# The opening of a six-layer kernel: order of the first loads, of the semaphore credits and of the constants' preparation

## The chip, the core and the metric

The kernel runs on one core of a Trainium2 chip, in one launch. The metric is the device time of one execution in microseconds (us); the median of several runs is what counts.

## What is computed (the reference, cut)

The input x is 16 sequences of 64 tokens of 256 numbers; ctx_1024 is a second sequence of 256 tokens for each of the 16. Six layers run one after the other, each added to x:

```python
x = x + _L0_xattn_ref(_layernorm(x), ctx_1024, ctx_1024, group_prob, mask, ...)   # 16 heads, 64 queries x 256 keys
x = x + _L0_attn_ref(_layernorm(x), ...)
x = x + _L0_ffn_ref(_layernorm(x), ...)          # 8 experts, weighted by how often each is chosen
x = x + _L1_xattn_ref(_layernorm(x), ctx_1024, ...)
x = x + _L1_attn_ref(_layernorm(x), ...)         # a linear recurrence over the sequence
x = x + _L1_ffn_ref(_layernorm(x), ...)          # attention, then a mixture of 8 experts, top 2
```

In the first layer the scores of a sequence's queries against its context are masked, exponentiated, multiplied with a matrix group_prob and normalised:

```python
logits = einsum('bhqd,bhkd->bhqk', q, k) / sqrt(dh) + (1.0 - mask) * -1e9
attn = softmax(logits) * group_prob
out = einsum('bhqk,bhkd->bhqd', attn, v) @ wo_k + wo_b
```

Everything is float32; products that need the precision are made of float16 halves.

## The kernel before, in words

The 1024 tokens lie in SBUF as 8 tiles of 128 rows (`x`). The program is written by hand, engine by engine: TensorE (PE), VectorE (DVE), ScalarE (ACT) and GpSimd (POOL) compute, SyncE (SP) issues nearly all transfers, on one queue. Each engine runs its list of instructions in order, and `hold(engine, signal, n)` makes it wait for a counter. All counters that layers share start with a credit of 1, given by SP ahead of its first transfer (L403 and L404). There are 53 such counters; 5 of them (`rows_turned`: stats, rstd, normed, turned, xt) serve the layer norm at the start.

**The opening.** SP loads the two halves of x (L407, L408), the pack of constants `const` and the first layer's weights `xa0` (L410, 1282 KB), then context 0, mask and group_prob of sequence 0, their transposed copy, the same for sequence 1 (L417 to L437), and then the weights of four later stages in one go: `sa` 1797 KB, `ffn` 2068 KB, `four` 576 KB, `ssm` 513.5 KB (L445). After them come contexts 2 to 4 (L415 to L417), each once the split of an earlier context has freed its buffer. POOL fills a few small tiles (L1432, L1433), waits for `const`, makes a float16 identity, a cleared `piece_out` and two more float16 constants (L1436 to L1439, counted by `made`), and only then goes on to the layer norm's inverse roots, in two halves of four tiles (L1462, L1463). DVE makes the statistics of x (L1743, L1746) and the normalised rows (L1749). POOL then splits into float16 halves the key weights (L1484, L1485), context 0 (L1503, L1504), the value weights and context 1. PE projects the keys of context 0 (L554 to L556), turns the normalised rows (L572); ACT copies them (L1181); PE projects queries (L626).

**The first layer, `cross("xa0")`,** is a software pipeline of 21 steps over 16 sequences. In step k PE projects keys of k, values of k-1, scores of k-1 (L672), DVE masks the scores of k-2 (L1808), ACT exponentiates them (L1222), POOL multiplies with group_prob (L1534) and, at the end of its step, turns the integer mask of k-1 into a float `neg` (L1526) that DVE's masking needs. Ahead of that POOL has split context k+1 and added a bias (L1457). SP's loop follows: for sequence b it loads mask and group_prob of b in four transfers of 64 KB, context b+3, and the transposed group_prob of b, each when its buffer is free:

```python
for b in range(2, SEQS):
    load_mask(b, b % 2)
    if b + 3 < SEQS:
        load_context("xa0", b + 3)
    load_gp_turned(b)
```

**After it.** SP loads three more packs, waits until `made` is 6 (the cleared `piece_out`), and clears a DRAM buffer `x_rows` from it (L473 and L474, 2990 KB). It then loads the first of 192 pieces of the last layer's weights (L460); POOL splits them in halves (L1478, L1479) beside the next layers and SP stores them. POOL's first such split waits for the clearing. In the second layer, `inner("sa")`, POOL does two pieces a step beside the biases and, from step 3, the inverse roots (L1444, L1445).

**Near the end** ACT exponentiates routing weights (L1379), copies rows (L1390) and then uses Silu (L1412), which needs another function table (an ACT_TABLE_LOAD); the first ACT instruction of the program loads a table too.

Of the kernel before, what the change touches and what calls it, by code (L numbers as in the profile page):

```python
# [25 lines left out]
ACT = mybir.ActivationFunctionType  # L26
# [16 lines left out]
PIECE = 512  # L43
# [8 lines left out]
CREDIT = 1  # L52
# [30 lines left out]
def hold(eng, signal, n):  # L83

    if isinstance(n, int) and n <= 0:
        return
    eng.wait_ge(signal.sem, n + (signal.base + CREDIT))
# [49 lines left out]
def build(nc, t):  # L137
    ctx = ExitStack()
    with ctx:
# [3 lines left out]
        def sem(name):  # L143
            return ctx.enter_context(nc.semaphore(name))


        W = {}
# [3 lines left out]
        for pack, fields in PACKS.items():  # L151
            cols = sum(fields.values())
            if pack in STAGED:
                whole = arena[:, taken:taken + cols]
# [25 lines left out]
        junk = sb("junk", D)  # L180
# [140 lines left out]
        def each(count, names):  # L321
# [21 lines left out]
            "la": signals({**inner_counts, **each(TILES, "shifted squared summed_up row_hi row_lo")}),  # L343
        }

        loads = {"x": ["x"], "x_rest": ["x_rest"], "const": ["const"], "xa0": ["xa0"], "sa": ["sa"], "ffn": ["ffn"], "ssm": ["four", "ssm"],
                 "late": ["xa1", "la", "moe"]}
        load_sems = {name: sem(f"loaded_{name}") for name in loads}
        loaded = {a: (load_sems[name], 16 * len(of)) for name, of in loads.items() for a in of}
# [21 lines left out]
        biases_split, chosen_, h_turned, hid_hi, hid_lo, out_taken = (  # L371
            sem(n) for n in ("biases_split", "block_chosen", "block_h_turned", "block_hid_hi", "block_hid_lo", "block_taken"))
        x_stored, prepared, added, hot_ready = (sem(n) for n in ("x_stored", "row_prepared", "rows_added", "hot_ready"))
        cleared = sem("cleared")
        dve_chain, pool_chain = sem("dve_chain"), sem("pool_chain")
        dve_passed, pool_passed, act_passed, sp_passed = (sem(e + "_passed") for e in ("dve", "pool", "act", "sp"))
        made = sem("made")
# [23 lines left out]

        @block.sync
        def _(sp):  # L403
            for counter, _ in shared.values():  # L404
                sp.sem_inc(counter, CREDIT)
            first = TILES * D // 2
            sp.dma_start(x[:, 0:first], t["x"][:, 0:first]).then_inc(loaded["x"][0], 16)  # L407
            sp.dma_start(x[:, first:], t["x"][:, first:]).then_inc(loaded["x_rest"][0], 16)  # L408
            for name in ("const", "xa0"):
                sp.dma_start(W[name]["whole"], t[name]).then_inc(loaded[name][0], 16)  # L410

            def load_context(st, b):

                hold(sp, G[st]["c_split"], b - 1)
                sp.sem_inc(sp_passed, 1)  # L415
                src = t["ctx"][bass.ds(b, 1), :, :].rearrange("b p n -> (b p) n")
                sp.dma_start(contexts[b % 2], src).then_inc(ctx_loaded[b % 2], 16)  # L417

            def load_gp_turned(b):

                hold(sp, G["xa0"]["pt_dve"], 2 * b - 2)
                sp.sem_inc(sp_passed, 1)
                src = t["gp_turned"][bass.ds(b, 1), :, :].rearrange("b p n -> (b p) n")
                sp.dma_start(gp_turned[b % 2], src).then_inc(gpt_loaded[b % 2], 16)
# [13 lines left out]

            if "xa0" in RUN:
                for b in range(2):  # L440
                    load_context("xa0", b)
                    load_mask(b, b)
                    load_gp_turned(b)
                for name in ("sa", "ffn", "four", "ssm"):
                    sp.dma_start(W[name]["whole"], t[name]).then_inc(loaded[name][0], 16)  # L445
                for b in range(2, 5):
                    load_context("xa0", b)
                for b in range(2, SEQS):
                    load_mask(b, b % 2)
                    if b + 3 < SEQS:  # L450
                        load_context("xa0", b + 3)
                    load_gp_turned(b)
            for name in ("xa1", "la", "moe"):
                sp.dma_start(W[name]["whole"], t[name]).then_inc(loaded[name][0], 16)

# [77 lines left out]
        def _(pe):  # L533
            pe.wait_ge(*loaded["const"])

            def turn_rows(g, h):

                hold(pe, g["normed"], h + 1)
                for c in range(DC):
                    last = pe.transpose(C[:, c * P:(c + 1) * P], xn[:, c * P:(c + 1) * P], ident)  # L540
                last.then_inc(g["turned"].sem, 1)
# [34 lines left out]
            def cross(st, opening=False):  # L576
# [1 line left out]
                wq = kc(w["wq"], D)  # L578
                wk, wv = [[kc(part, D) for part in pair] for pair in (wk_pair, wv_pair)]
                prev = G[PREV[st]]  # L580
                pe.wait_ge(*loaded[st])
                if st == "xa1" and not opening:
                    hold(pe, prev["xt"], TILES)

# [116 lines left out]
                def join_heads(h):  # L701
                    hold(pe, g["q_taken"], at_most(h + 3, TILES))
                    hold(pe, g["o_normed"], 2 * h + 2)
                    hold(pe, g["xt"], h)
                    for f in range(2):
                        last = pe.matmul(C[:, 256:512], ot[:, f * P:(f + 1) * P], kc(w["wo"], D)[:, f, :],
                                         start=f == 0, stop=f == 1)
                    last.then_inc(g["projected"].sem, 1)
# [456 lines left out]
        def _(act):  # L1165
# [7 lines left out]
            def copy_turned(g, h):  # L1173
# [2 lines left out]
                act.activation(XT[:, :, bass.ts(h, P)], C[:, 0:256].rearrange("p (c n) -> p c n", c=DC), ACT.Copy)\  # L1176
                   .then_inc(g["xt"].sem, 1)

            for i in range(0, TILES, 2):
                hold(act, G["ln"]["turned"], i + 2)  # L1180
                act.activation(XT[:, :, i * P:(i + 2) * P].rearrange("p c (t n) -> p c t n", t=2),  # L1181
                               S[:, i * D:(i + 2) * D].rearrange("p (t c n) -> p c t n", t=2, c=DC), ACT.Copy)\
                   .then_inc(G["ln"]["xt"].sem, 2)

            def cross(st):
                g, w = G[st], W[st]
# [190 lines left out]

            act.wait_ge(routed, 1)
            act.activation(wgt[:, 8:16], wgt[:, 0:8], ACT.Exp).then_inc(prep_act, 1)  # L1379

            def load_rows(b):
                act.dma_start(block_in[:, b % AHEAD, :], x_rows[b * BLOCK:(b + 1) * BLOCK, :])\
# [46 lines left out]
        def _(pool):  # L1429
# [2 lines left out]
                pool.memset(half[:, i:i + 1], value).then_inc(made, 1)  # L1432
            pool.memset(ones[:, :], 1.0).then_inc(made, 1)  # L1433
            pool.wait_ge(made, 4)
            pool.wait_ge(*loaded["const"])
            pool.tensor_copy(half_ident[:, :], ident).then_inc(made, 1)  # L1436
            pool.memset(piece_out[:, 0:2 * PIECE], 0.0).then_inc(made, 1)
            pool.tensor_copy(half_before[:, :], W["const"]["before"]).then_inc(made, 1)
            pool.tensor_copy(half_ones[:, :], ones[:, :]).then_inc(made, 1)  # L1439

            def inverse_root(g, h, eps, source, waited, signal, out=rstd[:, :], temp=var[:, :]):

# [16 lines left out]
            for half_of in range(2):  # L1459
# [3 lines left out]
                pool.tensor_tensor(first_rstd[:, r], first_var[:, r], half[:, 0:1].broadcast_to([P, 4]), ALU.pow)\  # L1463
                    .then_inc(G["ln"]["rstd"].sem, 4)
            chain.restart()

            def split_piece(s, n):

# [12 lines left out]
            def split_weights(pair, whole):  # L1481

                hi, lo = pair
                chain.link(pool.tensor_copy(hi, whole))  # L1484
                pool.tensor_tensor(lo, whole, hi, ALU.subtract).then_inc(w_split, 1)  # L1485
# [6 lines left out]

            def cross(st, opening=None):
                g, w, prev = G[st], W[st], G[PREV[st]]
                pool.wait_ge(*loaded[st])

                def split_context(b):

                    pool.wait_ge(ctx_loaded[b % 2], ctx_count(st, b))
                    hold(pool, g["v_projected"], b - 2)  # L1500
                    settle()
                    hi, lo = (context_pairs[b % 3][:, o:o + 512] for o in (0, 512))
                    chain.link(pool.tensor_copy(hi, contexts[b % 2]))  # L1503
                    pool.tensor_tensor(lo, contexts[b % 2], hi, ALU.subtract).then_inc(g["c_split"].sem, 1)  # L1504
# [31 lines left out]
                def step(k):  # L1536
                    h = k // 2
                    if k == 0 and st == "xa0":
                        split_weights(wk_pair, w["wk"])
                        split_context(0)  # L1540
                        split_weights(wv_pair, w["wv"])
                    if live(k, 3, SEQS):
                        spread_reciprocals(k - 3, (k - 3) % 2)
                    if k + 1 < SEQS and (st == "xa0" or k > 0):
                        split_context(k + 1)
                    if k % 2 == 1 and live(k, 1, SEQS):
                        hold(pool, prev["normed"], h + 1)
                        add_bias(g, h, w["bo"], prev["resid"] if st == "xa1" else prev["normed"])
                    if live(k, 2, SEQS) and st == "xa0":
                        weigh(k - 2, k % 2, (0,))  # L1550
                    if k % 2 == 0 and live(k, 6, SEQS):
                        root_of_variance(g, h - 3)
                    if live(k, 2, SEQS) and st == "xa0":
                        weigh(k - 2, k % 2, (2,))
                    if live(k, 1, SEQS) and st == "xa0":
                        negate_mask(k - 1, (k - 1) % 2, (k - 1) // 2)
                    if st == "xa1" and k < XA1_STEPS:
                        for j in range(2):
                            split_piece(j, k + XA1_PIECES // 2)
                    chain.restart()  # L1560
# [32 lines left out]

            if "xa0" in RUN:
                cross("xa0")
            if "sa" in RUN:
                inner("sa")
                pool.wait_ge(*loaded["xa1"])
                split_weights(wk_pair, W["xa1"]["wk"])
                split_weights(wv_pair, W["xa1"]["wv"])  # L1600
                chain.restart()
# [111 lines left out]
        def _(dve):  # L1713
# [36 lines left out]
                                  ALU.subtract, ALU.mult).then_inc(G["ln"]["normed"].sem, 1)  # L1750
            chain.restart()
            dve.wait_ge(*loaded["const"])

            def cross(st):
                g, w = G[st], W[st]
# [682 lines left out]
```

## Time and profile before

| what | us |
|---|---|
| median of 3 runs | 943.32 |
| lowest and highest of them | 942.46 and 943.66 |
| the profiled execution: from its first to its last instruction (its span) | 941.2 |

A time of the profiled execution apart from its span is not given; the span lacks what lies around the first and the last instruction. In the rows below each instruction (or a run of equal ones, xN) stands with its start and its duration in us, its engine, its line, what it writes and reads, and in brackets the idle time of its engine ahead of it with what ended that. "SPq" rows are the issue of a transfer; its landing is told apart. "PEclk" is the clock granted to TensorE, 1.00 being 2.4 GHz and 0.50 1.2 GHz.

### The profile page before, as it was taken

To read this page: it belongs to the slowest core of one execution; us is meant where nothing else is said; L and a number is where in the kernel's file an instruction comes from. 1 tells how busy PE (TensorE), PEld (TensorE's weight loads), DVE (VectorE), ACT (ScalarE), POOL (GpSimd) and SP (SyncE) were. 2 spreads that over 40 slices of the span, in tenths; PEclk is the share of its full clock that TensorE was granted. 3 is DMA by queue.
4 is the path that set the end of the run, shared out by engine and by line. 5 is a ranking of instruction groups with operands and counts; after the bars stand their busy time and mean duration, and the time that the engine had idled before them with its cause. 6 is when DMAs were issued, how large, how long until landed. Compare 5 with 4: busy or idle time off the path is not lost.

```text
span 941.2 us, 21528 instructions
## 1 busy us (share of the span) xinstructions
PE 772.6 (82%) x7322; PEld 564.7 (60%) x7322; DVE 532.5 (57%) x1448; ACT 427.7 (45%) x1493; POOL 464.4 (49%) x674
## 2 busy tenths in 40 slices
PE   1798998689977957799998675678659999999996
PEld 1577776578864423577777454567535656566664
DVE  3477777448864335578887476688663324233332
ACT  0677777335552413376666212477512333333331
POOL 4566764254447876797766147626545111111112
PEclk9999999879987979999999798889659999999999
DMA  8422321842324164464443430413263184355112
GB/s 278 171 81 62 85 72 38 294 135 69 115 91 135 60 198 145 142 204 143 153 147 123 168 130 1 134 47 111 92 227 126 31 292 128 75 159 164 23 13 23
DMA packets 65465, 114.94 MB, mean 122 GB/s; under 512 B 6352, under 2 KB 22480, under 8 KB 64720
## 3 DMA queue, kind: packets, MB, share of 16 engines
q1 hardware_dynamic: 58976, 106.29, 34.4%
q0 software_dynamic: 4080, 5.15, 3.3%
q10 hardware_dynamic: 2304, 2.13, 0.9%
q8 instruction: 63, 1.03, 0.4%
q14 instruction: 42, 0.34, 0.1%
HBM read 78.99 MB, written 34.55 MB: 121 GB/s over the span
## 4 chain that ended last, share of the span: by engine, by line
PE 57%; DVE 15%; ACT 8%; POOL 8%; issue 6%; DMA 4%; SPq 0%; POOLq 0%; DVEq 0%; another core or an unknown queue 0%; ACTq 0%
ACT probs L1281 5%; PE ps L656 5%; PE ps L1111 5%; PE ps L1112 4%; PE ps L1113 4%; PE ps L672 3%; DVE probs L1808 2%; PE ps L696 2%; PE ps L1135 2%; PE ps L554 2%; PE ps L1123 2%; PE ps L1137 2%; PE ps L1136 2%; PE ps L556 2%; PE ps L555 2%
## 5 line engine op out<-in xcount | busy, mean ns | idle before, releaser
L1708 POOL DMA_INDIRECT out_x<-vbuf,kbuf x23 | 35.9, 1559 | 178.8 <-ACT vbuf L1397 172.7
L1479 POOL TENSOR_TENSOR piece_out<-piece_in,piece_out 128x512 f16<-128x512 f32 x96 | 113.0, 1177 | 7.7
L2281 DVE TENSOR_TENSOR probs<-ps,ctx_t 128x512 f32<-128x512 f32 x46 | 29.6, 685 | 129.7 <-PE ps L1113 129.7
L656 PE MATMUL ps<-pack_const,probs 128*128 128x128 f32 x512 | 75.4, 280 | 4.6 <-issue 3.6
L1478 POOL CAST piece_out<-piece_in 128x512 f16<-128x512 f32 x96 | 61.7, 642 | 22.5 <-DMA piece_in<-in_w 21.9
L1111 PE MATMUL ps<-arena,qbuf 128*128 x184 | 71.0, 386 | 1.3 <-ACT qbuf L1390 1.3
L1112 PE MATMUL ps<-arena,qbuf 128*128 x184 | 70.8, 385 | 0.0
L1113 PE MATMUL ps<-arena,qbuf 128*128 x184 | 70.7, 384 | 0.0
L656 PEld LDWEIGHTS ps<-pack_const,probs 128*128 128x128 f32 x512 | 57.9, 142 | 21.1 <-issue 15.0
L1444 POOL TENSOR_TENSOR var<-mv,half 128x1 f32<-128x1 f32 x40 | 7.5, 188 | 120.3 <-DVE mv L1723 80.5
L1222 ACT ACTIVATE probs<-probs,mx 128x256 f32<-128x256 f32 x128 | 63.1, 498 | 4.4 <-DVE mx L1808 4.4
L956 PE MATMUL ps<-xt_all,arena 128*128 128x512 f32 x128 | 62.2, 642 | 0.0
L1211 ACT ACTIVATE pt<-ps 128x512 f32<-128x512 f32 x64 | 38.2, 597 | 48.1 <-PE ps L656 48.1
L1232 ACT ACTIVATE probs<-ps,mx 128x256 f32<-128x256 f32 x128 | 58.5, 483 | 3.4 <-DVE mx L1820 2.5
L1808 DVE CUSTOM_DVE_ANT_0 probs<-ps,neg 128x256 f32<-128x256 f32 x128 | 45.4, 420 | 9.9 <-issue 6.8
L1412 ACT ACTIVATE ctx_t<-ps 128x512 f32<-128x512 f32 x46 | 25.0, 594 | 57.0 <-PE ps L1113 57.0
L1340 ACT ACTIVATE probs<-ps,bec,counts 128x512 f32<-128x512 f32 x32 | 24.9, 777 | 57.1 <-PE ps L956 57.1
L1281 ACT ACTIVATE probs<-probs,mx 128x64 f32<-128x64 f32 x128 | 42.5, 333 | 17.7 <-DVE mx L1938 17.7
L1135 PE MATMUL ps<-arena,pt 128*128 x184 | 50.4, 274 | 0.0
L1137 PE MATMUL ps<-arena,pt 128*128 x184 | 50.2, 273 | 0.0
L1136 PE MATMUL ps<-arena,pt 128*128 x184 | 50.2, 273 | 0.0
L1512 POOL TENSOR_TENSOR scratch<-rsum,pack_const 128x256 f32<-128x256 f32 x32 | 19.7, 617 | 60.7 <-DVE rsum L1798 60.7
(317 smaller groups left out, 2187.1 us busy)
## 6 DMA issues: line engine op xcount, KB each, us to landing
piece_in<-in_w SPq DMA_DIRECT2D x96, 256.0 KB, 2.8
w_parts<-piece_out SPq DMA_DIRECT2D x96, 256.0 KB, 2.1
arena<-w_parts SPq DMA_DIRECT2D x8, 3072.0 KB, 13.2
ctx_t<-in_ctx SPq DMA_DIRECT2D x32, 256.0 KB, 2.9
x_rows<-piece_out SPq DMA_DIRECT2D x1, 2990.0 KB, 18.8
arena<-in_xa SPq DMA_DIRECT2D x2, 1282.0 KB, 7.8
qbuf<-x_rows ACTq DMA_DIRECT2D x16, 130.0 KB, 2.8
arena<-in_ffn SPq DMA_DIRECT2D x1, 2068.0 KB, 14.8
```

Source lines behind the costliest of these rows:

```text
L656: last = pe.transpose(AB[:, o:o + P], pr[:, 2 * c + n, kt * P:(kt + 1) * P], ident)
L956: last = pe.matmul(S[:, (u % 4) * 512:(u % 4 + 1) * 512], we[:, k, e, hh * P:(hh + 1) * P], XT[:, k, c * CHUNK:(c + 1) * CHUNK], start=k = ...
L1111: pe.matmul(bank, hi, w_hi, start=False, stop=False, skip_group_check=True)
L1112: pe.matmul(bank, lo, w_hi, start=False, stop=False, skip_group_check=True)
L1113: last = pe.matmul(bank, hi, w_lo, start=False, stop=k == DC - 1, skip_group_check=True)
L1135: pe.matmul(block_sums, hi, w_hi, start=False, stop=False)
L1136: pe.matmul(block_sums, lo, w_hi, start=False, stop=False)
L1137: last = pe.matmul(block_sums, hi, w_lo, start=False, stop=f == FT - 1)
L1222: act.activation(p, p, ACT.Exp, bias=mx[:, s * HEADS + n:s * HEADS + n + 1], scale=-1.0, accum_out=ssum[:, s * HEADS + n:s * HEADS + n + 1])\
L1281: last = act.activation(p, p if st == "la" else S[:, o:o + SEQ], ACT.Exp, scale=scale, bias=mx[:, s * HEADS + n:s * HEADS + n + 1], accum_ ...
L1479: pool.tensor_tensor(both[:, PIECE:], src, both[:, 0:PIECE], ALU.subtract).then_inc(piece_split, 1)
L1808: dve.tensor_tensor_reduce(out=probs[:, s * 2048 + n * KEYS:s * 2048 + (n + 1) * KEYS], in0=S[:, o:o + KEYS], in1=neg[:, s * KEYS:(s + 1) ...
```

## The change

SP gives only the 5 credits of `rows_turned` first, issues six loads (x in two halves, columns 0 to 1023 of `xa0` that hold the query and key weights, context 0, `const`, the rest of `xa0`), and then the other 48 credits; a new semaphore `credited` tells the four compute engines that these are given, and each waits for it after its part of the layer norm (PE at its start). POOL's wait for `const` and its four preparing instructions move behind the whole first layer. POOL and PE wait for the first part of `xa0` only; POOL waits for the rest ahead of splitting the value weights, PE ahead of its first output projection. ACT runs a copy of one element at its start and a Silu of one element after the routing Exp. The four large loads go one by one to the end of SP's loop for b = 5, 6, 7 and 8.

```diff
             for counter, _ in shared.values():
-                sp.sem_inc(counter, CREDIT)
+            for name in rows_turned:
+                sp.sem_inc(shared[name][0], CREDIT)
...
-            for name in ("const", "xa0"):
-                sp.dma_start(W[name]["whole"], t[name]).then_inc(loaded[name][0], 16)
+            sp.dma_start(W["xa0"]["whole"][:, 0:1024], t["xa0"][:, 0:1024]).then_inc(loaded["xa0_keys"][0], 16)
+            sp.dma_start(contexts[0], t["ctx"][0, :, :]).then_inc(ctx_loaded[0], 16)
+            sp.dma_start(W["const"]["whole"], t["const"]).then_inc(loaded["const"][0], 16)
+            sp.dma_start(W["xa0"]["whole"][:, 1024:], t["xa0"][:, 1024:]).then_inc(loaded["xa0"][0], 16)
+            for name, (counter, _) in shared.items():
+                if name not in rows_turned:
+                    sp.sem_inc(counter, CREDIT)
+            sp.sem_inc(credited, 1)
...
                 for b in range(2):
-                    load_context("xa0", b)
+                    if b == 1:
+                        load_context("xa0", b)
                     load_mask(b, b)
                     load_gp_turned(b)
-                for name in ("sa", "ffn", "four", "ssm"):
-                    sp.dma_start(W[name]["whole"], t[name]).then_inc(loaded[name][0], 16)
...
                     load_gp_turned(b)
+                    if 5 <= b < 9:
+                        name = ("sa", "ffn", "four", "ssm")[b - 5]
+                        sp.dma_start(W[name]["whole"], t[name]).then_inc(loaded[name][0], 16)
...
             pe.wait_ge(*loaded["const"])
+            pe.wait_ge(credited, 1)
...
-                pe.wait_ge(*loaded[st])
+                pe.wait_ge(*loaded["xa0_keys" if st == "xa0" else st])
...
+                    if st == "xa0" and h == 0:
+                        pe.wait_ge(*loaded["xa0"])
...
+            act.wait_ge(made, 4)
+            act.activation(junk[:, 0:1], ones[:, 0:1], ACT.Copy).then_inc(tables_near, 1)
             for i in range(0, TILES, 2):
...
+            act.wait_ge(credited, 1)
...
             act.activation(wgt[:, 8:16], wgt[:, 0:8], ACT.Exp).then_inc(prep_act, 1)
+            act.activation(junk[:, 0:1], ones[:, 0:1], ACT.Silu).then_inc(tables_near, 1)
...
             pool.wait_ge(made, 4)
-            pool.wait_ge(*loaded["const"])
-            pool.tensor_copy(half_ident[:, :], ident).then_inc(made, 1)
-            pool.memset(piece_out[:, 0:2 * PIECE], 0.0).then_inc(made, 1)
-            pool.tensor_copy(half_before[:, :], W["const"]["before"]).then_inc(made, 1)
-            pool.tensor_copy(half_ones[:, :], ones[:, :]).then_inc(made, 1)
...
             chain.restart()
+            pool.wait_ge(credited, 1)
...
-                pool.wait_ge(*loaded[st])
+                pool.wait_ge(*loaded["xa0_keys" if st == "xa0" else st])
...
                         split_context(0)
+                        pool.wait_ge(*loaded["xa0"])
                         split_weights(wv_pair, w["wv"])
...
                 cross("xa0")
+            pool.wait_ge(*loaded["const"])
+            pool.tensor_copy(half_ident[:, :], ident).then_inc(made, 1)
+            pool.memset(piece_out[:, 0:2 * PIECE], 0.0).then_inc(made, 1)
+            pool.tensor_copy(half_before[:, :], W["const"]["before"]).then_inc(made, 1)
+            pool.tensor_copy(half_ones[:, :], ones[:, :]).then_inc(made, 1)
             if "sa" in RUN:
...
             dve.wait_ge(*loaded["const"])
+            dve.wait_ge(credited, 1)
```

## Rows read from the trace of the kernel before

**Rows 1.** The page: the chain of work that ended last, by engine.

```profile
PE 57%; DVE 15%; ACT 8%; POOL 8%; issue 6%; DMA 4%; SPq 0%; POOLq 0%; DVEq 0%; another core or an unknown queue 0%; ACTq 0%
```

**Rows 2.** Timeline of the opening up to the inverse roots: SP, DVE, POOL.

```profile
0.72 0.16 POOL L1432 MEMSET half<- 128x1 f32 x3 [0.29 <-POOLq L2433]
3.83 0.39 SPq L407 DMA_DIRECT2D x<-in_x  x1
7.83 1.41 DVE L1743 BATCH_NORM_STATS2 top<-x 128x6 f32<-128x256 f32 x4 [7.83 <-DMA x<-in_x]
...
10.83 0.29 POOL L1436 CAST half_ident<-pack_const 128x128 f16<-128x128 f32 x1 [9.82 <-DMA pack_const<-in_const]
10.97 0.38 DVE L1746 BATCH_NORM_AGGREGATE logit<-top 128x2 f32<-128x6 f32 x4
...
13.91 0.19 POOL L1462 TENSOR_TENSOR logit<-logit,half 128x4 f32<-128x4 f32 x1
13.96 5.09 DVE L1749 TENSOR_SCALAR xn_all<-x,logit 128x256 f32<-128x256 f32 x8 [2.62 <-POOL logit L1463]
```

**Rows 3.** The timeline further, from the split of context 0 to the first scores.

```profile
17.75 1.15 POOL L1504 TENSOR_TENSOR kbuf<-ctx_t,kbuf 128x512 f16<-128x512 f32 x1
...
21.56 2.57 PE L572 MATMUL ps<-pack_const,xn_all 128*128 128x128 f32 x16
22.71 1.28 ACT L1181 ACT_TABLE_LOAD   x1 [22.71 <-PE ps L572]
24.00 2.07 ACT L1181 ACTIVATE xt_all<-ps 128x512 f32<-128x512 f32 x4
...
26.12 1.94 PE L626 MATMUL ps<-xt_all,arena 128*128 128x128 f32 x8 [1.99 <-ACT xt_all L1181]
...
31.96 1.15 PE L672 MATMUL ps<-kbuf,qbuf 32*128 32x256 f32 x16 [0.41 <-ACT qbuf L1205]
```

**Rows 4.** TensorE's clock, a window: busy us (instructions) by engine, PEclk, DMA share, GB/s.

```profile
26.00:29.70 3.70, 3.58 (x17) 3.02 (x18) 0.61 (x2) 0.79 (x3) 0.00 (x0) 0.54 0.93 384
```

**Rows 5.** PE's timeline, a matmul at full clock after a gap.

```profile
44.59 0.28 PE L554 MATMUL ps<-qbuf,gateT 128*128 128x256 f16 x1 [1.76 <-DVE pt L1783]
```

**Rows 6.** POOL's and DVE's timeline, from context 2's landing to the first masking.

```profile
32.38 0.61 POOL L1503 CAST gateT<-ctx_t 128x512 f16<-128x512 f32 x1 [9.83 <-DMA ctx_t<-in_ctx]
...
34.87 0.40 POOL L1526 TENSOR_SCALAR neg<-mask_i 128x256 f32<-128x256 int32 x1
...
35.50 0.42 DVE L1808 CUSTOM_DVE_ANT_0 probs<-ps,neg 128x256 f32<-128x256 f32 x1 [3.11 <-POOL neg L1526]
```

**Rows 7.** SP's timeline: transposed group_prob of sequences 5 and 6.

```profile
75.16 0.33 SPq L424 DMA_DIRECT2D qbuf<-in_gp_turned  x1
...
83.53 0.33 SPq L424 DMA_DIRECT2D qbuf<-in_gp_turned  x1
```

**Rows 8.** DVE's timeline: the first masking of sequences 6 and 7.

```profile
83.98 0.42 DVE L1808 CUSTOM_DVE_ANT_0 probs<-ps,neg 128x256 f32<-128x256 f32 x1 [0.44 <-issue]
...
93.63 0.42 DVE L1808 CUSTOM_DVE_ANT_0 probs<-ps,neg 128x256 f32<-128x256 f32 x1 [0.52 <-issue]
```

**Rows 9.** The page's DMA issues: count, KB each, median us to landing.

```profile
ctx_t<-in_ctx SPq DMA_DIRECT2D x32, 256.0 KB, 2.9
...
x_rows<-piece_out SPq DMA_DIRECT2D x1, 2990.0 KB, 18.8
```

**Rows 10.** Line L454's three loads; the quickest is the first, `xa1`, of 1282 KB.

```profile
DMA to landing us min/median/max: 6.4/8.5/9.6
```

**Rows 11.** Line L445's loads `sa`, `ffn`, `four`, `ssm`, issued from 13.72 to 15.04.

```profile
DMA to landing us min/median/max: 10.2/15.2/16.6
```

**Rows 12.** POOL's timeline at the start of the second layer.

```profile
187.38 0.61 POOL L1478 CAST piece_out<-piece_in 128x512 f16<-128x512 f32 x1 [3.13 <-DMA piece_in<-in_w]
...
219.97 0.19 POOL L1444 TENSOR_TENSOR var<-mv,half 128x1 f32<-128x1 f32 x1 [16.71 <-DVE mv L1723]
```

**Rows 13.** ACT's timeline: the first Silu, behind its table load.

```profile
709.17 1.08 ACT L1412 ACTIVATE ctx_t<-ps 128x512 f32<-128x512 f32 x2 [6.18 <-PE ps L1113]
```

More of the change, by code:

```diff
@@ L344, in build @@
         }
-        loads = {"x": ["x"], "x_rest": ["x_rest"], "const": ["const"], "xa0": ["xa0"], "sa": ["sa"], "ffn": ["ffn"], "ssm": ["four", "ssm"],
+        loads = {"x": ["x"], "x_rest": ["x_rest"], "const": ["const"], "xa0_keys": ["xa0_keys"], "xa0": ["xa0"], "sa": ["sa"], "ffn": ["ffn"], "ssm": ["four", "ssm"],
                  "late": ["xa1", "la", "moe"]}
@@ L373, in build @@
         x_stored, prepared, added, hot_ready = (sem(n) for n in ("x_stored", "row_prepared", "rows_added", "hot_ready"))
-        cleared = sem("cleared")
+        cleared, tables_near, credited = sem("cleared"), sem("tables_near"), sem("credited")
         dve_chain, pool_chain = sem("dve_chain"), sem("pool_chain")
@@ L403, in _ @@
         def _(sp):
-            for counter, _ in shared.values():
-                sp.sem_inc(counter, CREDIT)
+            for name in rows_turned:
+                sp.sem_inc(shared[name][0], CREDIT)
             first = TILES * D // 2
```

## The prediction

> **What bounds the kernel now.** I read the page's chain of waits first: TensorE's work and its steps carry most of it, transfers 4% [rows 1]. So the middle is a chain of engines handing work to each other, and a change to loads pays only where an engine stands still for one. The timeline of the first 36 us shows where. SP's first transfer is issued at 3.83, 3.1 us after POOL began; between lie the 53 credits, 3.11 / 53 = 0.059 us each. DVE stands until 7.83 for x, and POOL stands 9.82 us until `const` has come, then prepares constants while the statistics are being finished; so the second inverse root, for which the statistics were ready at 10.97 + 0.38 = 11.35, starts at 13.91 [rows 2]. From there POOL is busy to the end of context 0's split, 17.75 + 1.15 = 18.90, and PE starts. ACT loads a function table, 1.28 us, with four row copies waiting behind it, and PE waits 1.99 us for these [rows 3]. At last POOL waits 9.83 us for context 2, behind the four large loads; its `neg` is late by this, and DVE's first masking waits 3.11 us for it, to 35.50 [rows 6]. From that masking on the first layer is a pipeline whose steps wait on one another, and none of its rows points at a time of the opening. What the first masking gains should therefore be what the end gains.
>
> **The change part by part.** *Credits.* 48 of 53 move behind the first six loads: 48 x 0.059 = 2.8 us. x lands at 7.83 - 2.8 = 5.0 and the statistics are done at 11.35 - 2.8 = 8.5. The six issues, some 0.4 to 0.5 us each by the first one [rows 2], and 48 credits put `credited` near 7; the first that waits for it is POOL, after its roots, near 10. It costs nothing; if it came late, POOL's splits would stand behind it.
>
> *POOL's preparation.* With it gone, the first root (ready at 6.8) is over before 8.5, and the second starts at 8.5 in place of 13.91, a gain of 5.4. The work from there to the end of the split, 18.90 - 13.91 = 5.0, stays, so PE starts at 13.5. DVE's normalising, 5.09 us [rows 2], can start near 8.5 and is done at 13.6; PE wants it only after the keys, at 16.2. *The order of the loads:* `const`, third in the queue, had come by 10.83; the key part of `xa0`, now third and 68 KB larger, comes near 8.3 (POOL asks at 9.8), context 0 near 9, `const` near 11, the rest of `xa0` near 13.3, just as POOL asks for it after context 0. A late rest delays the value weights alone, which PE needs two products later.
>
> *The table.* PE's turning of the rows starts at 21.56 - 5.4 and ends at 18.7; ACT's copies start at 22.71 - 5.4 = 17.3 without the 1.28 us and take 2.07. The queries start at 26.12 - 5.4 - 1.3 = 19.4, a gain of 6.7 [rows 3]. The other table, for Silu, is worth nothing: after its load ACT still stands 6.18 us [rows 13].
>
> *The clock.* From 26.00 to 29.70, queries and keys of context 1, the granted clock was 0.54, that is mostly 1.2 GHz [rows 4], after PE's gap of 1.99 us [rows 3]. Those 3.70 us hold 3.70 x 0.54 = 2.0 us of full-clock work, so 1.7 us hang on it. The trace of before cannot show the new clock: ends 0 and 1.7. The new gap is 19.4 - 18.7 = 0.7 us, and PE came out of one of 1.76 us with a matmul of 0.28 us, the quick kind [rows 5]; I take 1.7, with less confidence than the rest.
>
> *Context 2.* The scores started at 31.96 and took 1.15; a handover (34.87 + 0.40 to 35.50) takes 0.23, so masking could have started at 33.34 and started at 35.50: 2.2 us [rows 3, 6]. Now context 2 is asked for when split 0 ends, near 13.8, and lands 2.9 later [rows 9]. POOL gets to it near 17.2, after value weights and context 1, and its `neg` follows 2.5 us behind the start of that split [rows 6], near 20; masking comes at 24.9. The wait goes, with some 4 us to spare; next in line is PE's own scoring.
>
> Sum at the first masking: 5.4 + 1.3 + 1.7 + 2.2 = 10.6.
>
> *The four loads.* Each now goes ahead of four mask and group_prob transfers on SP's only queue, and POOL's `neg`, and DVE's masking behind it, want those. Sequence 6: `sa` is issued at 75.16 + 0.38 = 75.54, and masking starts at 83.98 [rows 7, 8]. The four small transfers need 0.9 us more, `neg` with its handover 0.63 [rows 6]; so `sa` is free of cost if it lands within 6.9 us, and by the same reckoning from 83.53 to 93.63 `ffn` within 8.2. Dear end: 256 KB took 2.9 [rows 9] and `xa1`, 1282 KB, 6.4 [rows 10], 0.0034 us per KB; `sa` takes 8.2, `ffn` 9.1, and each delays the chain: 1.2 + 0.9 = 2.1. Cheap end: `la`, 1280 KB directly behind `xa1`, landed 8.5 after its issue, so both took about 9, 0.0026 us per KB; `sa` 7.0, `ffn` 7.7: nothing. `four` and `ssm`, near 4, fit either way. Each issue also holds SP for 0.4 us, with nothing due in it. I take 1.0, the middle: the two ends come from the same rows.
>
> The Trainium skill, DMA: Bandwidth & Descriptors (section Anatomy of one DMA), gives for a transfer issued by GpSimd 2.0 us and the bytes at 436 GB/s. By that, an estimate, `sa` takes 6.2 and `ffn` 6.9 us, the cost is nothing and the sum 10.6; these are SP's transfers, and the quickest row here, 6.4 for `xa1`, is slower than that page's 5.0.
>
> *The clearing, moved unasked.* `made` reaches 6 only after POOL's moved clear, so SP clears `x_rows` after the first layer. POOL is free at 187.38 - 3.13 = 184.3 [rows 12]; its preparation takes under 13.91 - 10.83 = 3.1 us [rows 2]. At 0.0034 us per KB the clearing takes 12.2, and POOL's first piece starts near 199 instead of 187.4, 12 us late, with biases and later pieces queued behind. But POOL then stood 16.71 us ahead of the first root of the second layer [rows 12]: cost nothing, next late at 16.7. Dear end: the 18.8 us that the clearing took behind other loads [rows 9], for 184.3 + 3.1 + 18.8 + 0.9 = 207, 19.7 late, 3.0 us lost. Nearer is the first, since nothing else will be queued.
>
> **The sum:** 10.6 - 1.0 = 9.6 us. The profiled span of 941.2 becomes 931.6; it lies 2.1 below the median of 943.3, which I keep: 933.7.
>
> **The rivals.** *Low clock:* transposes and a gap lower it again; 8.9 - 1.0 = 7.9 gained, 935.4. For it: rows 4 show just that stretch low. *The loads hide:* `sa` lands within its 6.9 us; 932.7. This is the page's case; rows 10 allow it at their cheap end. *x is not earlier:* the first transfer's landing hangs on something other than its issue; 2.8 less, 936.5. Nothing points to it, as DVE's wait ends 4.0 after the issue. *The clearing holds POOL:* up to 3.0 less, 936.7. *Slower:* the four loads at steps 5 to 8 hold the masks as long as in the opening, where they landed 10.2 to 16.6 us after issue [rows 11]. With 10.2 and three of 15.2, against 6.9 and 8.2 allowed (8 taken for the last two), that is 3.3 + 7.0 + 7.2 + 7.2 = 24.7 lost, 15 slower, 958. It decides when the four lose over 10.6 in sum. Against it: those four stood behind each other; now each goes alone.
>
> **How the numbers follow.** Forecast 0.45, low clock 0.25, loads hidden 0.13, x not earlier 0.04, clearing 0.06, slower by the loads 0.04, other 0.03. The range runs from all gains less the spread of the runs, 932.7 - 1.2 = 931.5, to low clock with dear loads and that spread, 943.3 - 8.9 + 2.1 + 1.2 = 937.7. About 0.2%, 1.9 us, is what a measurement here can tell from none. Faster 0.91, same 0.05 (clearing and dear loads together), slower 0.04.
>
> **What would show it.** In the new profile: DVE's first statistics near 5.0, PE's first matmul near 13.5, queries near 19.4 with no table load ahead, first masking near 25, masking of sequences 6 and 7 ending a wait for `neg` by about 1 us in sum, POOL's first piece about 12 us later than before against the layer's start, and no new wait at the first root. Wrong, if the period of the first layer's steps changes outside 5 to 8, or POOL still waits for a load in the opening.

## The result and the profile after

The changed kernel took 930.86 us (median of 4 runs, 928.45 to 933.54), the kernel before 943.49 in the same comparison (4 runs, 942.46 to 945.87): a ratio of 0.9864, 95% interval 0.9839 to 0.9889. It is faster, as forecast, but the time lies just below the range, whose low end was 931.5. The profiled execution took 931.05 us, its span is 929.2, 1.9 less.

The opening first: the timeline of the changed kernel (start, duration, engine, line, what it writes and reads, idle time ahead), beside [rows 2, 3, 6].

```profile
0.72 1.28 ACT L1192 ACT_TABLE_LOAD   x1 [0.72 <-PEq L2452]
...
1.03 0.39 SPq L407 DMA_DIRECT2D x<-in_x  x1
...
5.03 1.40 DVE L1761 BATCH_NORM_STATS2 top<-x 128x6 f32<-128x256 f32 x4 [5.03 <-DMA x<-in_x]
...
8.63 0.28 POOL L1473 TENSOR_TENSOR logit<-logit,half 128x4 f32<-128x4 f32 x1 [0.23 <-DVE logit L1764]
...
13.85 0.37 PE L564 MATMUL ps<-kbuf,qbuf 128*128 128x256 f16 x1 [13.85 <-POOL kbuf L1516]
...
17.52 2.30 ACT L1195 ACTIVATE xt_all<-ps 128x512 f32<-128x512 f32 x4 [15.30 <-PE ps L582]
...
19.78 0.40 POOL L1538 TENSOR_SCALAR neg<-mask_i 128x256 f32<-128x256 int32 x1
...
19.88 1.16 PE L636 MATMUL ps<-xt_all,arena 128*128 128x128 f32 x8 [0.85 <-ACT xt_all L1195]
...
24.07 1.15 PE L682 MATMUL ps<-kbuf,qbuf 32*128 32x256 f32 x16 [0.41 <-ACT qbuf L1220]
25.43 0.42 DVE L1827 CUSTOM_DVE_ANT_0 probs<-ps,neg 128x256 f32<-128x256 f32 x1 [0.93 <-PE ps L682]
```

Read it against the four terms. x lands at 5.03 instead of 7.83. The second root starts at 8.63, no longer behind POOL's preparation. The copies start at 17.52 with no table load ahead, as that ran at 0.72 in ACT's idle time. The first masking no longer waits for `neg`, which was made at 19.78, but for the scores. It starts at 25.43, 10.07 earlier than in [rows 6]; 10.6 was forecast.

The clock in that stretch, from the windows of the changed kernel (busy us and instructions of PE, PEld, DVE, ACT, POOL, then PEclk, DMA share, GB/s), beside [rows 4]:

```profile
19.88:21.60 1.72, 1.72 (x15) 1.64 (x16) 0.28 (x2) 0.67 (x2) 0.31 (x1) 1.00 0.47 152
```

The queries and keys of context 1 ran at the upper level. Then the first of the moved loads, `sa`: the timeline of SP, POOL and DVE around sequence 6.

```profile
65.48 1.56 SPq L460 DMA_DIRECT2D arena<-in_sa  x1
67.23 0.48 SPq L442 DMA_DIRECT2D mask_i<-in_mask  x1
...
76.09 0.40 POOL L1538 TENSOR_SCALAR neg<-mask_i 128x256 f32<-128x256 int32 x1 [5.20 <-remote]
...
76.71 0.42 DVE L1827 CUSTOM_DVE_ANT_0 probs<-ps,neg 128x256 f32<-128x256 f32 x1 [3.23 <-POOL neg L1538]
...
84.19 0.41 POOL L1538 TENSOR_SCALAR neg<-mask_i 128x256 f32<-128x256 int32 x1 [1.34 <-remote]
```

And the DMA issues of that stretch (KB each, median us to landing):

```profile
arena<-in_ffn SPq DMA_DIRECT2D x1, 2068.0 KB, 9.5
arena<-in_sa SPq DMA_DIRECT2D x1, 1797.0 KB, 9.6
...
mask_i<-in_mask SPq DMA_DIRECT2D x4, 64.0 KB, 7.0
```

`sa` lands at 65.48 + 9.6 = 75.1, `neg`, which needs the mask behind it in the queue, starts 1.0 later, and masking follows. In [rows 8] masking of sequence 6 ended an idle time of 0.44 and waited for nobody's data; now it stands 3.23 for `neg`. Its start, 83.98 before, is 76.71: a gain of 7.27, so 2.80 of the 10.07 are lost here. From there to the last sequence the gain is 7.27 to 7.29 at every first masking, so `ffn`, `four` and `ssm` cost nothing here. Neither sign of being wrong came: no sequence of the first layer but this one shifted, and POOL waits for no load in the opening.

What was moved past the first layer, in POOL's and SP's timeline (beside [rows 12]) and ACT's (beside [rows 13]):

```profile
176.55 0.38 SPq L482 DMA_DIRECT2D x_rows<-piece_out  x1
...
188.69 0.61 POOL L1490 CAST piece_out<-piece_in 128x512 f16<-128x512 f32 x1 [11.05 <-DMA piece_in<-in_w]
...
211.48 0.19 POOL L1455 TENSOR_TENSOR var<-mv,half 128x1 f32<-128x1 f32 x1 [7.17 <-DVE mv L1741]
...
681.07 1.28 ACT L1395 ACT_TABLE_LOAD   x1
682.36 0.20 ACT L1395 ACTIVATE junk<-ones 128x1 f32<-128x1 f32 x1
689.46 0.60 ACT L1406 ACTIVATE qbuf<-ps 128x512 f16<-128x512 f32 x1 [6.90 <-PE ps L1096]
```

POOL waits 11.05 for its first piece, and at the first root of the second layer it still stands 7.17 of the 16.71 before: covered, as forecast. Behind Silu's table ACT stands idle for 6.90.

So the order of the work explains 7.3 us, and the comparison gave 12.6. In the trace the gain is 7.28 at 157 us, 8.8 near 578, and 12.0 at the end; 3 us of that came between 607 and 638 us of the trace of before. No line of the change lies there, but the clock does: the windows give 0.91 for 600 to 640 us before and 1.00 for the same work, 588 to 628, here.

### The profile page after: what moved, and what is told of

It reads as the page before. It is cut to its first block, busy times and chain, and to the rows that moved or that the text cites. A ratio compares the mean times of both kernels' runs of the same rounds, so it can differ in the third digit from the quotient of the medians.

```text
span 929.2 us, 21532 instructions
## 1 busy us (share of the span) xinstructions
PE 767.4 (83%) x7322; PEld 561.0 (60%) x7322; DVE 535.0 (58%) x1448; ACT 428.5 (46%) x1495; POOL 465.4 (50%) x674
## 4 chain that ended last, share of the span: by engine, by line
PE 56%; DVE 16%; ACT 9%; POOL 8%; issue 6%; DMA 4%; SPq 1%; POOLq 0%; DVEq 0%; another core or an unknown queue 0%; ACTq 0%
ACT probs L1296 5%; PE ps L666 5%; PE ps L1123 5%; PE ps L1124 4%; PE ps L1125 4%; PE ps L682 3%; DVE probs L1827 2%; PE ps L1147 2%; PE ps L706 2%; PE ps L564 2%; PE ps L1135 2%; PE ps L1149 2%; PE ps L1148 2%; PE ps L566 2%; PE ps L565 2%
## 5 line engine op out<-in xcount | busy, mean ns | idle before, releaser
L1491 POOL TENSOR_TENSOR piece_out<-piece_in,piece_out 128x512 f16<-128x512 f32 x96 | 114.9, 1197 | 7.7
L1355 ACT ACTIVATE probs<-ps,bec,counts 128x512 f32<-128x512 f32 x32 | 24.9, 777 | 57.2 <-PE ps L968 57.2
```

Source lines behind the costliest of these rows:

```text
L1491: pool.tensor_tensor(both[:, PIECE:], src, both[:, 0:PIECE], ALU.subtract).then_inc(piece_split, 1)
```

## The experiments

In the table "first" and "16th" are the gains over [rows 6] and over the same trace at DVE's first masking of the first and of the last sequence of layer one. "At equal clock" is the gain in time from one least-squares fit over the 178 runs whose clock is on record, a constant for each kernel and one slope on the run's mean granted clock; the slope is 5.4 us per 0.01 (plus or minus 0.4), the residual 1.3 us, and each plus or minus is a 95% interval. Beside these experiments the kernel before was run 73 times: median 943.50, from 935.87 to 947.66, the mean clock from 0.937 down to 0.918 at these ends. Averaged over its runs the mean clock is 0.925 for the kernel before and between 0.924 and 0.926 for every other, so no change here is seen to move it.

| kernel | runs | median us | ratio to before (95%) | first | 16th | at equal clock |
|---|---|---|---|---|---|---|
| changed, first comparison | 4 | 930.86 | 0.9864 (0.9839 to 0.9889) | 10.1 | 7.3 | 7.9 ± 0.6 (all 22 runs) |
| changed, again | 12 | 933.05 | 0.9902 (0.9870 to 0.9934) | 9.4 | 7.6 | |
| changed, third time | 6 | 934.89 | 0.9917 (0.9884 to 0.9950) | 10.2 | 8.1 | |
| loads back in the opening | 12 | 938.96 | 0.9972 (0.9945 to 0.9999) | 2.1 | 2.1 | 3.9 ± 0.8 |
| before, with the loads moved alone | 12 | 942.41 | 0.9995 (0.9970 to 1.0020) | 3.8 | 0.5 | 1.3 ± 0.8 |
| loads behind the context | 8 | 932.78 | 0.9905 (0.9873 to 0.9937) | 10.6 | 10.6 | 10.3 ± 0.7 (all 14 runs) |
| the same again | 6 | 934.32 | 0.9883 (0.9850 to 0.9915) | 10.4 | 10.4 | |
| `sa` in two halves | 12 | 935.14 | 0.9928 (0.9900 to 0.9955) | 9.6 | 8.2 | 8.1 ± 0.8 |
| all credits first | 12 | 937.45 | 0.9948 (0.9920 to 0.9976) | 6.7 | 4.9 | 5.3 ± 0.8 |
| constants first | 12 | 940.03 | 0.9973 (0.9953 to 0.9992) | 5.4 | 3.4 | 2.9 ± 0.8 |
| no early table | 9 | 936.86 | 0.9936 (0.9911 to 0.9958) | 7.4 | 5.7 | 6.4 ± 0.9 |

**The changed kernel again**, without an edit.

> The changed kernel, unaltered, timed and profiled a second time. Theory A: of the 12.6 us gained, 7.3 are made by the order of work (10.07 at the first masking, less 2.80 lost at the masking of sequence 6), and the other 5 come from where TensorE's low-clock stretches fall in later layers, which differs from one execution to the next. Then the gain at the masking of sequence 15 is 7.3 again, within 0.1, but the stretches of granted clock 0.50 behind the first layer lie elsewhere than in the first profile (none from 588 to 653 there), and the total may lie anywhere from 929 to 936. Theory B: the change itself speeds up a later layer. Then the gains by stage repeat, 7.3 to the end of the first layer, 8.8 by 586 us of before, 12.0 at the end, and the total is 931 within 1.

12 runs gave 933.05, from 930.30 to 940.57: one program, 10 us of spread. The windows show where: one stretch of time in the profiled execution above and the same stretch in this one.

```profile
345.00:560.00 215.00, 176.98 (x1715) 135.92 (x1714) 150.78 (x321) 106.66 (x360) 139.61 (x203) 0.96 0.46 149
```

```profile
345.00:560.00 215.00, 179.70 (x1695) 136.33 (x1693) 143.83 (x300) 105.17 (x353) 135.14 (x192) 0.92 0.46 152
```

In equal time the trace has 20 fewer matmuls at 0.92 than at 0.96. This execution, of 940.57 us, had gained 7.58 at the 16th masking and next to nothing at 564; it ended 2.4 us ahead of the traced execution of before. The second theory, by which the gain behind layer one repeats, falls with that; of the first the 7.3 came within 0.3, not 0.1, and the runs reached above its 936. So what the change does is read at the end of layer one. What later layers add or take goes with the clock.

**The loads back in the opening.**

```diff
                     load_gp_turned(b)
+                for name in ("sa", "ffn", "four", "ssm"):
+                    sp.dma_start(W[name]["whole"], t[name]).then_inc(loaded[name][0], 16)
...
-                    if 5 <= b < 9:
-                        name = ("sa", "ffn", "four", "ssm")[b - 5]
-                        sp.dma_start(W[name]["whole"], t[name]).then_inc(loaded[name][0], 16)
```

> The changed kernel with the four weight loads back behind the transposed group_prob of sequence 1. Theory A: context 2 again queues behind them, issued near 14.3 and landing near 28 to 30; neg follows 2.5 us behind and the first masking comes near 32 in place of 25.4 (6.5 lost); the 2.8 us at sequence 6 are not lost. Net 3.7 slower than the changed kernel: about 934.6. Rival: the weights in the opening cost nothing because the first scores set the pace, then it is 2.8 faster than the changed kernel, 928.

The timeline of POOL and DVE in this kernel:

```profile
30.27 0.61 POOL L1514 CAST gateT<-ctx_t 128x512 f16<-128x512 f32 x1 [12.78 <-DMA ctx_t<-in_ctx]
...
33.40 0.42 DVE L1826 CUSTOM_DVE_ANT_0 probs<-ps,neg 128x256 f32<-128x256 f32 x1 [8.63 <-POOL neg L1537]
```

PE started its queries at 20.15, much as in the changed kernel, and all of it ran into the wait for context 2, which grew from 9.83 [rows 6] to 12.78. Masking was expected near 32 and came at 33.40. Without moving the loads, the earlier opening is worth 2.1 there; at equal clock 4.0 (7.9 - 3.9) are gone, 3.7 had been expected.

**The kernel before with the loads moved alone.**

```diff
-                for name in ("sa", "ffn", "four", "ssm"):
-                    sp.dma_start(W[name]["whole"], t[name]).then_inc(loaded[name][0], 16)
...
                     load_gp_turned(b)
+                    if 5 <= b < 9:
+                        name = ("sa", "ffn", "four", "ssm")[b - 5]
+                        sp.dma_start(W[name]["whole"], t[name]).then_inc(loaded[name][0], 16)
```

> The kernel before with nothing changed but the four weight loads, which move to the end of SP's loop for sequences 5 to 8. Theory A: context 2 comes early and the first masking gains the 2.2 us of its wait; sa ahead of the masks of sequence 6 costs 2.8 as it does in the changed kernel; at sequence 15 the kernel is 0.6 behind the kernel before. So this part alone is worth nothing, or a little less. Rival: the cost at sequence 6 belongs to the changed opening, then 2.2 is kept.

The first masking gained 3.8 where 2.2 was expected, and 3.3 of that went again: 1.7 at sequence 6, where masking waits 2.18 for `neg`, 0.4 at 7 and 1.2 at 8, which were not expected and whose cause was not followed. In time nothing can be measured. Its opening shows one thing more, in PE's timeline and a window:

```profile
26.11 1.16 PE L627 MATMUL ps<-xt_all,arena 128*128 128x128 f32 x8 [2.19 <-ACT xt_all L1182]
```

```profile
26.00:29.70 3.70, 3.60 (x32) 3.23 (x32) 0.61 (x2) 1.87 (x6) 0.00 (x0) 1.00 0.06 21
```

Behind a gap of 2.19 us the same work ran at full clock, where in [rows 3, 4] it ran at half speed behind one of 1.99. By the sum, 2.2 for context 2 and 1.7 for the clock, that is the rest of the 3.8; that moving the loads brought the clock is not shown.

**The loads behind the context**, ahead of the transposed group_prob, where SP waits longest.

```diff
                         load_context("xa0", b + 3)
-                    load_gp_turned(b)
                     if 5 <= b < 9:
                         name = ("sa", "ffn", "four", "ssm")[b - 5]
                         sp.dma_start(W[name]["whole"], t[name]).then_inc(loaded[name][0], 16)
+                    load_gp_turned(b)
```

> The changed kernel with each of the four loads issued behind the context load of its step, ahead of the transposed group_prob, so that the four mask and group_prob transfers of that step go ahead of it. Theory A: the wait of masking 6 for neg goes, the gain of 10.07 stays to the end of the first layer, 2.8 faster than the changed kernel: about 928. Rival: the next thing behind the load, transposed group_prob or the next mask, is late instead and takes back 1 to 3 us: 929 to 931.

Timeline of SP, POOL and DVE, then the DMA issues from 58 to 68 us, of this kernel:

```profile
58.60 0.43 SPq L459 DMA_DIRECT2D arena<-in_sa  x1
...
65.10 0.47 SPq L442 DMA_DIRECT2D mask_i<-in_mask  x1
...
70.34 0.40 POOL L1538 TENSOR_SCALAR neg<-mask_i 128x256 f32<-128x256 int32 x1
...
73.40 0.42 DVE L1827 CUSTOM_DVE_ANT_0 probs<-ps,neg 128x256 f32<-128x256 f32 x1 [0.44 <-issue]
```

```profile
arena<-in_sa SPq DMA_DIRECT2D x1, 1797.0 KB, 7.3
...
mask_i<-in_mask SPq DMA_DIRECT2D x2, 64.0 KB, 2.6
```

`sa` goes out 6.5 us ahead of the masks of sequence 6, lands in 7.3, and `neg` waits for nothing. All 10.57 of the first masking are still there at the sixteenth. The loss in the changed kernel is thus `sa`'s place in the queue. In time the median is 932.78, not the 928 expected; only at equal clock does the gain stand out.

That the first masking gained 10.57 here and 10.07 in the changed kernel is not the loads' doing, as the first of them goes out over 33 us behind it. PE's turning of the rows, which starts between 16.3 and 16.5 in all of these, took 2.12 us here, 2.66 in the changed kernel's first trace and 3.29 in its second, and the first masking follows 6.3 to 6.5 behind its end. The changed kernel's own three traces differ by 0.7 in "first".

**`sa` in two halves**, the second at step 9.

```diff
-                    if 5 <= b < 9:
-                        name = ("sa", "ffn", "four", "ssm")[b - 5]
-                        sp.dma_start(W[name]["whole"], t[name]).then_inc(loaded[name][0], 16)
+                    if 5 <= b < 10:
+                        name = ("sa", "ffn", "four", "ssm", "sa")[b - 5]
+                        part = slice(0, 1797) if b == 5 else slice(1797, None) if b == 9 else slice(0, None)
+                        sp.dma_start(W[name]["whole"][:, part], t[name][:, part]).then_inc(loaded[name][0], 16)
```

> The changed kernel with the load sa in two halves of 898 KB, the first where it was (sequence 5), the second at sequence 9. Theory A: the masks of sequence 6 are late because sa's packets (67.5 to 73.2 in the trace) stand ahead of theirs (73.0 to 76); half of sa ends 2.8 us earlier, the wait of masking 6 for neg shrinks to 0 to 0.3, and the gain at sequence 15 is 9.8 to 10.1 in place of 7.28. At sequence 10 the second half is hidden likewise. At equal mean clock 2.5 to 2.8 faster than the changed kernel. Rival: not sa's bytes but SP's longer issue (1.56 us) or the small packets themselves make the masks late; then 1 to 2.8 us stay lost.

DVE's timeline at sequence 7:

```profile
85.43 0.42 DVE L1828 CUSTOM_DVE_ANT_0 probs<-ps,neg 128x256 f32<-128x256 f32 x1 [1.94 <-POOL neg L1539]
```

The loss at sequence 6 went, as expected, and one of 1.4 came at sequence 7, which no theory had: `ffn` is dear too, as it landed in 9.5 against the 8.2 that the prediction allowed it. In the changed kernel, where it also took 9.5, it is free because `sa` has already made the pipeline late by more. At equal clock the halves are level with the changed kernel, where 2.5 to 2.8 us less were expected.

**All credits first.**

```diff
-            for name in rows_turned:
-                sp.sem_inc(shared[name][0], CREDIT)
+            for counter, _ in shared.values():
+                sp.sem_inc(counter, CREDIT)
...
-            for name, (counter, _) in shared.items():
-                if name not in rows_turned:
-                    sp.sem_inc(counter, CREDIT)
```

> The changed kernel with all 53 credits again ahead of the first load. Theory A: everything from the first load to the first masking is 2.8 us later (48 x 0.059), the rest moves with it: 2.8 slower than the changed kernel, about 933.7. Theory B or chance in the clock: the total differs from that by the spread of the runs, some 2 us either way, while the masking of sequence 15 is later by 2.8 all the same.

DVE's timeline:

```profile
7.94 1.41 DVE L1758 BATCH_NORM_STATS2 top<-x 128x6 f32<-128x256 f32 x4 [7.94 <-DMA x<-in_x]
```

x landed at 7.94 instead of 5.03, 2.9 later where 2.8 was expected. The first masking came 3.4 later, as the turning of the rows took 3.28 against 2.66, and at equal clock 2.6 of the gain are gone (7.9 - 5.3). The term stands; x does hang on the credits. The median, 937.45, lies above the 933.7 expected.

**Constants first**: POOL's wait and its four instructions back ahead of the roots.

```diff
             pool.wait_ge(made, 4)
+            pool.wait_ge(*loaded["const"])
+            pool.tensor_copy(half_ident[:, :], ident).then_inc(made, 1)
...
                 cross("xa0")
-            pool.wait_ge(*loaded["const"])
-            pool.tensor_copy(half_ident[:, :], ident).then_inc(made, 1)
...
```

> The changed kernel with POOL's wait for const and its four preparing instructions back ahead of the inverse roots. Theory A: const, now fifth in the queue, has landed at 9.9; the preparation takes 1.7, the second root starts near 13 in place of 8.6, and all to the end of the first layer is 4.4 later: a gain over the kernel before of 5.7 at the first masking and 2.9 at that of sequence 15, against 10.07 and 7.28. At equal mean clock about 4.4 slower than the changed kernel, whose gain at equal clock was 7.7. The clearing comes early again, and gains nothing. Rival: the early clearing, off the second layer's start, is worth 1 to 3 us and shows as a larger gain behind the first layer.

POOL's timeline:

```profile
10.14 0.29 POOL L1452 CAST half_ident<-pack_const 128x128 f16<-128x128 f32 x1 [9.14 <-DMA pack_const<-in_const]
...
13.23 0.19 POOL L1478 TENSOR_TENSOR logit<-logit,half 128x4 f32<-128x4 f32 x1
```

POOL stood until 10.14 for `const`, the second root started at 13.23, the first masking at 30.06, 4.6 later than in the changed kernel, 4.4 expected; at equal clock 5.0 (7.9 - 2.9) are gone. No larger gain shows behind the first layer, so that the clearing is early again brought nothing.

**No early table.**

```diff
-            act.wait_ge(made, 4)
-            act.activation(junk[:, 0:1], ones[:, 0:1], ACT.Copy).then_inc(tables_near, 1)
```

> The changed kernel without the one-element copy at ACT's start, so the table load again stands ahead of the row copies. Theory A: the load starts with the first turned rows at 17.5, the copies at 18.8; first masking and sequence 15 come 1.0 to 1.3 later than in the changed kernel (gains 8.8 to 9.1 and 6.0 to 6.3 over the kernel before). Rival: a longer gap of PE ahead of the queries also lowers its granted clock as in the kernel before, then 1.3 + 1.7 = 3.0 later.

PE's timeline and a window of this kernel:

```profile
20.93 2.04 PE L636 MATMUL ps<-xt_all,arena 128*128 128x128 f32 x8 [2.05 <-ACT xt_all L1193]
```

```profile
21.00:22.50 1.50, 1.50 (x7) 1.50 (x8) 0.00 (x0) 0.60 (x2) 0.00 (x0) 0.50 0.09 33
```

The queries start 1.05 later and run at half speed; the first masking starts at 28.13, 2.70 later. The other 1.65 are the clock, as the sum had it (1.7). The rival of the expectation came true, not its first theory, which had 1.0 to 1.3. At equal clock 1.5 (7.9 - 6.4) are gone; the fit takes this stretch's low clock out with the rest.

**Loads behind the context and the changed kernel, once more on one chip.**

> The four loads between the context load and the transposed group_prob, as in the run before of this name. If what the profile showed there (no wait for neg at sequence 6, the whole gain of the opening kept) counts in time, this kernel is 2 to 3 us faster than the changed one at the same mean granted clock: masking of sequence 15 at least 10 us earlier than in the kernel before, median near 931 beside 933. The rival, that the later steps of the first layer take the 2.8 us back, has it equal to the changed kernel within 1 us at the same clock.

> The changed kernel itself once more, beside the one above on the same chip. Gain at the masking of sequence 15 between 7 and 8 us; time 7.5 to 8 us less than the kernel before at the same mean clock, median between 931 and 936. The rival, that the 12.6 us of the first comparison were the change's own, gives a median 12 to 13 us below the kernel before on this chip too.

The first kept 10.4 at the sixteenth masking, as expected, and the second 8.1, just above the 7 to 8 expected; the medians, 934.32 and 934.89, lie closer than the 2 us expected. Over all runs the means differ by 1.2 ± 1.9 us, which settles nothing; at equal clock by 2.4 ± 0.9. The 12.6 us of the first comparison did not come back: 9.2 here.

## Why the prediction was right or wrong

*What decides.* That the gain of the first masking is carried through the pipeline is shown: in all eleven traces the gain at the sixteenth masking is the first one less what is lost at sequences 6 to 8, and in all kernels it is within 1.8 us of the gain at equal clock.

*Credits, preparation, table, context 2.* Forecast for x 5.0, for the second root 8.5, for PE's first matmul 13.5, for the queries 19.4, for masking 24.9; measured 5.03, 8.63, 13.85, 19.88, 25.43. Taken back alone, credits, preparation and table cost 3.4, 4.6 and 2.7 at the first masking (2.6, 5.0 and 1.5 at equal clock); the sum had 5.4 for credits and preparation together, 2.8 of it by the credits, and 3.0 for table and clock. Taken back, credits and preparation cost 8.0 in sum against that 5.4: they overlap and may not be added. For context 2 the loads had to go back, and that showed what a list of terms hides: they hold only together. The opening without the moved loads is worth 2.1 at the first masking, the loads without the opening 3.8, both 10.1.

*The clock, 1.7.* The size was right. Its cause was put too simply: a gap of about 2 us was followed by low clock in two traces and by full clock in one. The early table takes the gap down to 0.85, and full clock followed a gap of 0.75 to 0.91 in every trace with it. The transfers of the opening do not decide it either: with the loads back, the queries and keys from 20.15 to 23.50 ran at 1.00 beside a DMA share of 1.00, and without the early table at 0.50 beside one of 0.09. What does decide it stays open.

*The four loads, forecast 1.0: the first step that failed, by its size.* The reckoning held: masking is free if `sa` lands within 6.9 us, and `neg` follows 0.9 us behind it. `sa` landed in 9.6, 8.8 and 8.9 in the three traces of the changed kernel; less 6.9 that is 2.7, 1.9 and 2.0, and lost were 2.8, 1.9 and 2.0. The 7.0 to 8.2 that I gave it came from loads with nothing small behind them [rows 9, 10], and with nothing small close behind it `sa` did take 7.3 and 7.8, in the two traces of the loads behind the context. With the masks, group_prob and a context following it in the queue it took 8.4 to 9.6 in the seven traces that load it so, 0.6 to 2.3 more. That these transfers take their share of the same engines is my reading; shown is only that the place makes the difference. By the Trainium skill, DMA: Bandwidth & Descriptors (Anatomy of one DMA), `sa` would need some 6.2 us, an estimate from the 2.0 us and 436 GB/s that the page has for GpSimd's transfers; all nine landings of `sa` out of the first layer's loop were slower. The rival that the loads hide fell with `sa`. `ffn`'s 0.9 was nothing, hidden by `sa`; in the run with `sa` in halves it was 1.4.

*Clearing and Silu's table, 0.* Right: 9.5 of the 16.71 us of slack were used, 12 had been reckoned.

*Sum and range.* 9.6 forecast, 7.3, 7.6 and 8.1 at the end of layer one, 7.9 ± 0.6 at equal clock. By that alone the changed kernel should have come out near 935.6, slower than forecast. It came out at 930.86, *below* the range, and the second step that failed is why: the range took 1.2 us, the spread of the three runs shown, for the spread of executions. The four runs of the first comparison had mean clocks of 0.930 to 0.935, on average 0.932; the 73 runs of before average 0.925, as do the 18 later runs of the changed kernel. At 5.4 us per 0.01, the 0.0077 between them, unrounded, is 4.2 us, and 935.6 less 4.2 is 931.4, within the residual of what was measured. With all 22 runs the median is 933.0, near the 933.7 forecast, and partly by luck, as the clock's share and the loads' error offset each other. One sum among the rivals is wrong: 24.7 lost less 10.6 gained is 14.1, for 957 and not 958; nothing hung on it. Open: why TensorE's low stretches fall elsewhere in each execution. The runs show that they do and how the time goes with them, not the cause.

## What to carry to other kernels

A large load on a queue that also brings small, due data costs by its place: put it directly behind the last thing that is due, where the queue would wait anyway, and count what follows it as part of its landing time. Changes of an opening can hide behind one another, so measure them together and taken back one by one. Where single runs move by 1% with the clock, read a gain of 1% from the trace at the end of the stage that was changed, and take the range from many executions.

## What was not expected of the hardware

One program's executions differ by up to 12 us in 943 with the mean granted clock (0.918 to 0.937), 5.4 us per 0.01. The issue of one load held SP for 1.56 us in the first trace of the changed kernel (0.42 and 0.43 in the others), and `sa` landed latest, 9.6, in that trace.
